# Centring the value weight per head once, in place of the head outputs of every batch

### Which function is being tuned?

```python
r = xr @ W_r.T
k = xk @ W_k.T
v = xv @ W_v.T
g = jax.nn.silu(xg @ W_g.T)
w = time_decay + jnp.tanh(xw @ time_decay_w1) @ time_decay_w2
...
y = _lion_attention(to_h(r), to_h(k), to_h(v), -jnp.exp(to_h(w)))   # einsum('bhij,bhjk->bhik', A, v)
y = y.transpose(0, 2, 1, 3).reshape(Bn * Tn, Dn)
eps = 1e-05 * 64.0
yg = y.reshape(Bn * Tn, Hh, Kk)
mu = jnp.mean(yg, axis=-1, keepdims=True)
var = jnp.var(yg, axis=-1, keepdims=True)
yn = ((yg - mu) * jax.lax.rsqrt(var + eps)).reshape(Bn * Tn, Dn) * ln_w + ln_b
y = yn.reshape(Bn, Tn, Dn)
return y * g @ W_o.T
```

### Which lines change?

The value weight (transposed: inputs on partitions, outputs along the row) has the mean of each group of 16 outputs subtracted once, in the prologue, on VectorE; TensorE waits for it ahead of the first batch. The head outputs are then centred as they come. The step `yT` on VectorE is gone, ScalarE squares from the bank, and the scaling of `head_norm` reads the bank and releases it. `ln_w` and `ln_b` are halved once, in place of the halving that ended `head_norm`; GpSimd waits for that ahead of its first batch.

```diff
+        affine_halved = sem("affine_halved")
+        values_centred = sem("values_centred")
...
+            pool.wait_ge(affine_halved, 1)
             chain_ = Chain(pool, main_pool_chain, 2 * (4 * 2))
...
             def y_tokens(p):
                 b, v = p.y_result(1)
-                act.wait_ge(emptied[b], v)
-                ac.activation(slot(p.u, SQ), slot(p.u, YC), ACT.Square).then_inc(at("squared", p.g)[0], 1)
+                act.wait_ge(full[b], v)
+                ac.activation(slot(p.u, SQ), banks[b][:, :], ACT.Square).then_inc(at("squared", p.g)[0], 1)
...
             dve.wait_ge(small_in, 16 * 10)
-            chain_ = Chain(dve, main_dve_chain, 2 * 30)
+            link(vc.tensor_scalar(lnw[:, :], lnw[:, :], 0.5, None, ALU.mult))
+            vc.tensor_scalar(lnb[:, :], lnb[:, :], 0.5, None, ALU.mult).then_inc(affine_halved, 1)
+            wv = w("v", 0, 0, FT * D).rearrange("p (h d) -> p h d", d=HD)
+            head_mean = gn[0][:, 0, :]
+            b, v = pre(f"w{W_AT['v'] // 4}")
+            dve.wait_ge(emptied[b], v)
+            link(vc.reduce_sum(head_mean, wv, AX.X))
+            link(vc.tensor_scalar(head_mean, head_mean, 1.0 / HD, None, ALU.mult))
+            vc.tensor_tensor(wv, wv, head_mean.unsqueeze(2).to_broadcast([P, FT * NH, HD]), ALU.subtract)\
+              .then_inc(values_centred, 1)
+            chain_ = Chain(dve, main_dve_chain, 2 * 26)
...
-            def y(p):
-
-                u = p.u
-                b, v = p.y_result(1)
-                dve.wait_ge(full[b], v)
-                chain_.link(p, vc.reduce_sum(gn[u][:, 0, :], heads(banks[b][:, :]), AX.X))
-                chain_.link(p, vc.tensor_scalar(gn[u][:, 0, :], gn[u][:, 0, :], 1.0 / HD, None, ALU.mult))
-                vc.tensor_tensor(heads(slot(u, YC)), heads(banks[b][:, :]),
-                                 gn[u][:, 0, :].unsqueeze(2).to_broadcast([P, TT * NH, HD]), ALU.subtract)\
-                  .then_inc(emptied[b], 1)
...
                 root = gn[u][:, 2, :]
-                chain_.link(p, vc.tensor_tensor(heads(slot(u, ZN)), heads(slot(u, YC)),
-                                                root.unsqueeze(2).to_broadcast([P, TT * NH, HD]), ALU.mult))
+                b, v = p.y_result(1)
+                vc.tensor_tensor(heads(slot(u, ZN)), heads(banks[b][:, :]),
+                                 root.unsqueeze(2).to_broadcast([P, TT * NH, HD]), ALU.mult).then_inc(emptied[b], 1)
                 dve.wait_ge(*at("affine_ready", p.g))
+                dve.wait_ge(emptied[b], v)
                 chain_.link(p, vc.tensor_tensor(slot(u, ZN), slot(u, ZN), slot(u, GW), ALU.mult))
-                chain_.link(p, vc.tensor_tensor(slot(u, ZN), slot(u, ZN), slot(u, GB), ALU.add))
-                vc.tensor_scalar(slot(u, ZG), slot(u, ZN), 0.5, None, ALU.mult).then_inc(at("gated_ready", p.g)[0], 1)
+                vc.tensor_tensor(slot(u, ZG), slot(u, ZN), slot(u, GB), ALU.add).then_inc(at("gated_ready", p.g)[0], 1)
...
-                      "yT": y,
...
             pe.wait_ge(small_in, 16 * 10)
 
+            pe.wait_ge(values_centred, 1)
```

More of the change, by code:

```diff
@@ L315, in mk_vit_tower @@
         THG, KTM, SBD, AB = 3, 13, 14, 5
-        YF, YC, SQ, ZN, ZG, ZTs = 5, 6, 7, 8, 9, 10
+        YF, SQ, ZN, ZG, ZTs = 5, 7, 8, 9, 10
         HF = 2
```

### What does the profiler show before the change?

How to read it: one execution, slowest core, us unless ns; L and a number is a source line. 1 busy time by engine, 2 the same in 40 slices (tenths; PEclk the granted TensorE clock), 3 DMA queues, 4 the chain that set the end, 5 groups by cost and what they waited for, 6 DMA issues and landing times.

```text
span 623.3 us, 12375 instructions
## 1 busy us (share of the span) xinstructions
PE 550.6 (88%) x4597; PEld 437.8 (70%) x4597; DVE 418.9 (67%) x931; ACT 266.0 (43%) x593; POOL 211.6 (34%) x298
## 2 busy tenths in 40 slices
PE   4915997876879999999999999999999999987997
PEld 4815984564756787778677868776888678855776
DVE  5897631354879874986498659866975795588642
ACT  2634454432463553355245524551554265224320
POOL 3099703103354521352135222522242323043100
PEclk9958997996999999999999999999999999977999
DMA  8901231010010001000100010000000000000000
GB/s 251 264 3 36 60 81 17 0 18 2 0 18 2 1 2 35 0 4 0 38 2 1 2 35 1 2 1 18 1 1 1 19 1 0 2 17 2 1 18 17
DMA packets 29916, 15.12 MB, mean 24 GB/s; under 512 B 18536, under 2 KB 28448, under 8 KB 29856
## 3 DMA queue, kind: packets, MB, share of 16 engines
q1 hardware_dynamic: 29856, 14.30, 9.1%
HBM read 10.11 MB, written 4.19 MB: 23 GB/s over the span
## 4 chain that ended last, share of the span: by engine, by line
PE 55%; DVE 22%; POOL 8%; ACT 7%; issue 6%; DMA 1%; SPq 0%; DVEq 0%; ACTq 0%; POOLq 0%
PE bank L1523 17%; PE bank L1531 13%; PE bank L1705 5%; PE bank L1515 4%; PE bank L1489 3%; DVE arena L1267 3%; PE bank L1738 2%; DVE arena L1294 2%; DVE arena L1286 2%; PE bank L1429 2%; POOL arena L654 2%; ACT arena L886 2%; PE bank L1550 1%; PE bank L1424 1%; POOL arena L724 1%
## 5 line engine op out<-in xcount | busy, mean ns | idle before, releaser
L1523 PE MATMUL bank<-arena,weightsT 128*128 128x256 f32 x640 | 149.7, 386 | 0.7 <-ACT arena L782 0.7
L1531 PE MATMUL bank<-weightsT,arena 128*128 128x256 f32 x576 | 135.1, 384 | 4.1 <-DVE arena L1204 2.6
L1523 PEld LDWEIGHTS bank<-arena,weightsT 128*128 128x128 f32 x640 | 119.5, 191 | 24.0 <-issue 6.6
L1531 PEld LDWEIGHTS bank<-weightsT,arena 128*128 128x128 f32 x576 | 108.5, 191 | 23.8 <-issue 4.1
L724 POOL TENSOR_TENSOR arena<-arena,xT 128x512 f32<-128x512 f32 x40 | 46.6, 1190 | 104.6 <-DVE arena L1267 104.6
L1328 DVE COPY_PREDICATED arena<-above,bank 128x256 f32<-128x256 int32 x128 | 46.2, 438 | 28.7 <-ACT arena L999 28.7
L999 ACT ACTIVATE arena<-bank 128x256 f32<-128x256 f32 x128 | 38.8, 389 | 35.9 <-PE bank L1705 35.8
L1489 PE MATMUL bank<-arena 128*64 128x32 f32 x1024 | 34.3, 233 | 20.9 <-POOL arena L654 20.0
L1515 PE MATMUL bank<-ident,arena 128*128 128x128 f32 x224 | 35.7, 286 | 16.6 <-ACT arena L886 9.3
L683 POOL TENSOR_SCALAR shift<-meanvar 128x2 f32<-128x2 f32 x24 | 4.8, 202 | 134.0 <-DVE meanvar L1171 134.0
L1489 PEld LDWEIGHTS bank<-arena 128*64 128x64 f32 x1024 | 34.0, 151 | 21.4 <-issue 21.4
(11 more groups left out here) (198 smaller groups left out, 946.1 us busy)
## 6 DMA issues: line engine op xcount, KB each, us to landing
generated_tokens<-out_sb SPq DMA_DIRECT2D x16, 128.0 KB, 2.5
tokens_in<-generated_tokens SPq DMA_DIRECT2D x16, 128.0 KB, 2.9
out<-out_sb SPq DMA_DIRECT2D x8, 256.0 KB, 2.1
arena<-in_x SPq DMA_DIRECT2D x2, 512.0 KB, 4.9
arena<-in_L_attn_qkv_w SPq DMA_DIRECT2D x1, 768.0 KB, 8.2
arena<-in_L_ffn_w_gate SPq DMA_DIRECT2D x1, 768.0 KB, 9.2
arena<-in_L_ffn_w_up SPq DMA_DIRECT2D x1, 768.0 KB, 10.8
arena<-in_L_ffn_w_down SPq DMA_DIRECT2D x1, 768.0 KB, 10.2
```

The source lines that it names most:

```text
L1523: last = mm(bank2(b)[:, ft, :], w(name, kt, c0 + ft * P, P), x[:, kt, :], start=(kt == 0), stop=(kt == FT - 1))
L1531: last = mm(bank2(b)[:, tt, :], x(kt, tt), w(name, kt, 0, D), start=(kt == 0), stop=(kt == kts - 1))
```

### How long did it take before?

| What | Value |
|---|---|
| time, median of 3 runs (lowest to highest) | 626.04 us (623.62 to 626.64) |
| time of the profiled execution | 625.06 us |
| its span | 623.3 us |
| TensorE matmul busy | 550.6 us (88%) |
| TensorE weight load busy (overlaps) | 437.8 us (70%) |
| VectorE busy | 418.9 us (67%) |
| ScalarE busy | 266.0 us (43%) |
| GpSimd busy | 211.6 us (34%) |
| mean granted TensorE clock | 0.959 of full speed |
| TensorE matmuls busy in 50 us from 150, 200, 250, 300 us | 44.13, 49.28, 48.91, 47.16 us |
| the same from 350, 400, 450, 500, 550 us | 48.84, 49.27, 49.34, 46.75, 43.83 us |
| VectorE busy in 50 us from 200, 250, 300, 350, 400, 450 us | 34.68, 39.37, 35.78, 37.69, 36.70, 34.67 us |

### What happened to the run time?

The kernel now needs 0.54% less time.

The changed kernel takes 622.05 us (median of 6 runs, 620.84 to 622.84); the kernel before, measured beside it, 625.66 us (6 runs, 623.62 to 627.23). The ratio is 0.9946, with a 95% interval of 0.992 to 0.9973: faster by 0.54%.

A forecast was written before the change was run, and what follows sets the result against it. The prediction took TensorE to bound the steady stage, so VectorE's savings count only where TensorE waits behind it. From 626.04 us it took 3.2 us for seven batches and 0.8 us in the drain: 622.0 us, range 618.8 to 625.2.

The forecast's parts named there:

- its two terms: Gains taken off 626.04 us: 3.2 us over seven batches in the steady stage and 0.8 us in the drain.
- That TensorE bounds the steady stage: Stretches of 50 us from 200 to 500 us hold 47.2 to 49.3 us of matmuls; VectorE savings count only where TensorE waits.
- The cost of the operations: Per batch VectorE loses operations of 691, 181, 692 and 426 ns, 2.0 us; scaling from the bank stays about 692 ns.
- VectorE's mixing step would start 0.75 us earlier: Mixing began at 308.46 behind the removed operations, its first matmul result estimated there at about 307.7; 0.75 us comes off.
- TensorE's wait ahead of its transposes of the attention probabilities would fall by half: Waits behind ScalarE's copies, which follow VectorE's score maximum: 4.4 us in six waits, 140 to 540 us; about half goes.
- The steady stage would win 0.45 us a batch, 3.2 us over seven: Half of the wait behind ScalarE's copies plus some other short waits: estimated 0.45 us a batch, 3.2 us over seven.
- some of the other short waits: TensorE waits in a batch hanging on VectorE's later steps, which also gain the halving's 0.43 us; no separate size given.
- Another 0.8 us in the drain: Batch 7's mixing follows batch 6's head sum with little work beside it; removing that work wins 0.8 us.
- The bank of the head outputs could be held until the scaling: The bank is held longer, until the scaling, but that is long before its next use; no cost was counted.
- The centring would be hidden in the prologue: Centring costs about 1.6 us once, after the weight copy near 90.2 us, while VectorE idles until tokens land at 92.51.
- The slower rival: Late centring delays the first batch by 1.6 us plus about 0.7 of halved vectors, gains hidden: 628.3 us; slower, chance 0.05.
- ScalarE's early square: In each batch ScalarE's square no longer waits for VectorE; no gain of its own was given.

### Why was the prediction right?

The forecast was 622.0 us, the measured time 622.05 us against 625.66 us before. The main cause of the 3.6 us is that VectorE has 2.0 us less to do in every batch on its chain from the mixing through the head norm to the scan and the factors, on which TensorE waits in short pieces: those waits fell from 8.5 to 4.6 us between 195 and 540 us, and six batch-to-batch laps of the steady stage (the starts of batch 1's to batch 7's low-rank matmuls) from 363.30 to 359.14 us. The mechanism was right, but the total agrees better than its two terms do, and that is luck.

- That TensorE bounds the steady stage, so that only a part of VectorE's saving would count: right. In six laps VectorE lost 11.6 us of work (264.6 to 252.9 busy), and 4.16 came back, about a third. Before the change TensorE idled for 9.1 us in these laps, and no more than that could be won by waiting less.
- The cost of the operations: right. The scaling takes 691 ns from the bank, against 692 from the arena. The Trainium skill, page "VectorE: DVE Perf Modes", section "The perf-mode tier table", has fp32 `tensor_tensor` at its base rate wherever its operands lie, and a faster tier for fp32 `tensor_scalar` from SBUF; the trace agrees, with 692 ns for a 128x512 product against 426 ns for the halving of the same shape.
- VectorE's mixing step would start 0.75 us earlier, since its first result was taken to be there at 307.7, about 0.9 us behind the first mixing matmul: mis-sized. After the change it starts 1.16 us behind the first mixing matmul (306.05 to 307.21), before it was 1.66 us (306.80 to 308.46). That is 0.50 us: VectorE now waits for TensorE up to 1.16 us behind that matmul, and the head sum and subtraction had run largely in that wait.
- TensorE's wait ahead of its transposes of the attention probabilities would fall by half: right, it fell from 4.4 to 2.4 us. With the weight centred and the halving left in each batch it fell just as far, to 2.3; with the head sum and subtraction put back on a constant, and only the halving gone, it was 5.4. But it isn't the place that decides. With the head variance moved behind VectorE's score maximum, on which this wait hangs, the wait vanished, and the laps became 5.93 us longer: other waits, for the factors and the normed heads, brought the sum from 4.6 to 8.4 us, and the same matmuls were busy for 2.2 us longer.
- The steady stage would win 0.45 us a batch, 3.2 us over seven: mis-sized. Half of the wait at the probability transposes is 0.37 us a batch, so that less than 0.1 was left for "some of the other short waits". The laps won 0.69 us each, 4.16 over six, 0.33 of it at the probability transposes and 0.36 elsewhere. The term lacked the halving's weight: it stands late in the chain, where VectorE has no gaps, and moved alone it won 0.32 us a lap of its 0.43. The centring alone won 0.42 a lap of its 1.56.
- Another 0.8 us in the drain: wrong. In the drain the mixing matmuls wait for ScalarE's tanh, and the head sum ran beside that. The mixing started 1.22 us behind its first matmul before (546.74 to 547.96) and 1.16 after (543.85 to 545.01): 0.06 us. From batch 7's low-rank matmuls to the last output addition the profile has 74.83 us before and 75.11 after; with the weight centred and the halving left in it was 74.00, with the second group of mixing matmuls at 2.4 GHz (0.37 us each), which in the other two ran at 1.2 GHz (0.63 us). In these profiles the clock outweighs the change there.
- The bank of the head outputs could be held until the scaling: right, no TensorE wait ahead of the next batch's head outputs appears between 195 and 540 us.
- The centring would be hidden in the prologue: right. It ended at 92.51, and VectorE still waited 0.67 us for its tokens. The slower rival, the centring delaying the first batch, didn't occur. The profile after does start batch 1 1.26 us later (183.12 against 181.86), but 0.73 us of that were there when the prologue's table matmuls ended (86.70 against 85.97), before the centring and the halving of the vectors (a VectorE operation ahead of both started at 70.65 against 69.85). The rest arose between 94 and 181 us, where the mean granted clock was 0.88 after and 0.90 before; that the clock accounts for it is not shown.
- ScalarE's early square was given no term, rightly: with the head sum and subtraction put back on VectorE, on a constant, and the square still early, three quarters of the gain were gone (362.29 us for the laps).

So the two misses, at least 1.0 us too little in the steady stage (3.2 forecast for seven batches, 4.16 measured in six laps) and 0.8 forecast in the drain, where the profile shows none of it, partly cancelled; that the total came out within 0.1 us is luck. The two profiles differ by only 2.6 us in span (623.3 to 620.7), since the later start of batch 1 (1.26) and the end (0.28) took back part of the 4.16. What stays open is the share of the start and of the clock at the end: the times of whole runs spread by more than the terms, and no run isolates them.

### What carries over to other kernels?

Price a removed instruction by where it stands in its engine's order, not by its duration: the same three VectorE instructions (a sum over the heads, a small multiply and a subtraction), 1.56 us, cost 0.53 us a batch in a gap ahead of a wait for TensorE and 1.63 us a batch behind it, where the engine runs without gaps. When one short wait of the bounding engine shrinks, look at the next one downstream before counting it as won; moving work to spare the first wait can make the kernel slower with nothing added. Where whole times spread by several us, measure a stretch of many batches at one clock in the traces.

### What did the runs show of the hardware?

The time of one and the same kernel moved by up to 7 us (the kernel before: 622.9 to 630.3 us) with the mean granted clock of the execution, 0.959 to 0.956 in the runs up to 626.3 us and 0.954 and less in those above. The steady stage has no part in it in the profiles: over the six laps the granted clock was 1.00 in all seven, two of them of executions with a mean of 0.948 (629.6 and 630.4 us). The start and the end, where TensorE has idle stretches, are where the clock differs. So it does between the kernel before and the changed one, though the batches' steps in these stretches are the same in both.

```profile
150.00:160.00 10.00, 10.00 (x58) 7.40 (x53) 4.71 (x11) 3.25 (x8) 4.91 (x5) 0.83 0.01 2
...
170.00:180.00 10.00, 6.80 (x89) 4.88 (x91) 8.50 (x25) 5.44 (x16) 8.29 (x13) 1.00 0.01 2
```

```profile
150.00:160.00 10.00, 9.04 (x65) 6.71 (x62) 5.24 (x14) 4.05 (x11) 4.45 (x4) 0.95 0.00 0
...
170.00:180.00 10.00, 7.36 (x77) 5.03 (x75) 7.80 (x24) 5.09 (x15) 8.22 (x13) 0.83 0.01 2
```

The columns behind the stretch are its length, the busy us and counts of PE, PEld, DVE, ACT and POOL, then PEclk, DMA share and GB/s; the first fence is the kernel before. From 170 to 180 us the clock stayed at full in the first and was 0.83 in the second; from 150 to 160 us it was 0.83 and 0.95. The Trainium skill, page "TensorE: Matmul & The Clock Gate", section "What's actually happening", has the moment of the clock's transition vary from run to run. The two profiles, of two kernels, agree with that and don't show it alone.
